# Reordering the first loads of a graph layer on two DMA queues, and splitting pieces finer up to step 23

### Which function is being tuned?

```python
h = jnp.maximum(_layernorm(x, axis=-1), 0.0)
support = jnp.matmul(h, W)
out = jax.nn.relu(jnp.matmul(adj, support) + b)
return x + out
```

### Which lines change?

SyncE's queue now takes all of step 0 but its second piece, and both pieces of step 1, in order. ScalarE's queue keeps only step 0's second piece and the x tiles 1 to 3 and 4 to 7. From step 8 to step 23 a step comes in three pieces of two blocks in place of two pieces of three blocks. The rectifying of h is done after the last piece where a step has three, after the first where it has two. W and b are loaded at step 30 (before: at step 7), and split at steps 36 and 38 (before: 9 and 13).

```diff
--- before.py
+++ after.py
@@ -34,7 +34,7 @@
 
 FOUR_PASS = 2
 
-NARROW_UNTIL = 8
+NARROW_UNTIL = 24
 WARMING = 8
 X_SLOTS = 4
 Z_SLOTS = 2
@@ -258,10 +258,9 @@
 
             sp.dma_start(x_sb[:, 0, 0:P], x_batches[0]).then_inc(x_first_landed, 16)
 
-            for t in range(FOUR_PASS):
-                for i in range(0, len(split_of(t)), 2):
-                    load_piece(t, i)
-            for t in range(FOUR_PASS, ALL_STEPS):
+            for i in (0, 2, 3):
+                load_piece(0, i)
+            for t in range(1, ALL_STEPS):
                 if t == 2:
                     load_x(3)
                 if mean_at(t) is not None:
@@ -274,7 +273,7 @@
                     sp.wait_ge(low_ready, halved(t - RAW_SLOTS))
                 for i in range(len(split_of(t))):
                     load_piece(t, i)
-                if t == 7:
+                if t == 30:
                     sp.dma_start(W_sb[:, :], W).then_inc(params_landed, 16)
                     sp.dma_start(bias[:, :], b).then_inc(params_landed, 16)
                 n = drained_at(t, 0)
@@ -362,13 +361,12 @@
 
             act.wait_ge(warm_ready, 1)
             nc.scalar.activation(unread[:, :], warm[:, 0:1], ACT.Square)
-            for j, (t, i) in ((1, (0, 1)), (2, (0, 3)), (None, (1, 1))):
-                act.dma_start(raw[:, t, columns_of(t, i)], adj_piece(t, i)).then_inc(raw_landed[t][i], 16)
-                if j is not None:
-                    first, end = BATCHES[j]
-                    at = first % 4 * P
-                    act.dma_start(x_sb[:, x_slot(j), at:at + (end - first) * P], x_batches[j]) \
-                       .then_inc(x_landed[x_slot(j)], 16)
+            act.dma_start(raw[:, 0, columns_of(0, 1)], adj_piece(0, 1)).then_inc(raw_landed[0][1], 16)
+            for j in (1, 2):
+                first, end = BATCHES[j]
+                at = first % 4 * P
+                act.dma_start(x_sb[:, x_slot(j), at:at + (end - first) * P], x_batches[j]) \
+                   .then_inc(x_landed[x_slot(j)], 16)
             for t in range(FOUR_PASS, ALL_STEPS):
                 if t >= HIGH_SLOTS + FOUR_PASS:
 
@@ -379,11 +377,11 @@
                     act.wait_ge(raw_landed[t % RAW_SLOTS][i], landed(t, i))
                     nc.scalar.activation(high[:, t % HIGH_SLOTS, cols], raw[:, t % RAW_SLOTS, cols],
                                          ACT.Copy).then_inc(high_ready, 1)
-                    if i == len(split_of(t)) - 2 and rectified_at(t) is not None:
+                    if i == (0 if t >= NARROW_UNTIL else len(split_of(t)) - 1) and rectified_at(t) is not None:
                         rectify(rectified_at(t))
                 if squares_at(t) is not None:
                     square(*squares_at(t))
-                if t == 9:
+                if t == 36:
                     act.wait_ge(params_landed, 32)
                     nc.scalar.activation(W_high[:, :], W_sb[:, :], ACT.Copy).then_inc(W_high_ready, 1)
                 n = drained_at(t, 0)
@@ -533,7 +531,7 @@
                     nc.vector.tensor_tensor(h_low[:, 0:FOUR_PASS, :], h_first[:, :, :],
                                             h_high[:, 0:FOUR_PASS, :].bitcast(F32),
                                             ALU.subtract).then_inc(early_low, 1)
-                if t == 13:
+                if t == 38:
                     dve.wait_ge(W_high_ready, 1)
                     nc.vector.tensor_tensor(W_low[:, :], W_sb[:, :], W_high[:, :].bitcast(F32),
                                             ALU.subtract).then_inc(W_low_ready, 1)
```

### Where does the old version spend its time?

The page is one execution under the profiler, slowest core; times in us unless marked ns, Lnnn a source line. Parts: engine busy times, 40 slices in busy tenths (PEclk is TensorE's granted clock), DMA queues, the critical chain, the costliest instruction groups (busy, mean ns, idle before and its releaser), DMA issues.

```text
span 723.1 us, 7868 instructions
## 1 busy us (share of the span) xinstructions
PE 715.5 (99%) x3125; PEld 586.1 (81%) x3125; DVE 619.0 (86%) x371; ACT 513.7 (71%) x378; POOL 167.6 (23%) x99
## 2 busy tenths in 40 slices
PE   8999999999999999999999999999999999999997
PEld 4878888888888888888888888888888888888886
DVE  5989999989999888988789888888888888888894
ACT  2888888888887767756667766667676767767562
POOL 3326555444455202321011000000000000133123
PEclk9999999999999999999999999999999999999999
DMA  9999999999999999999999999999999999999992
GB/s 354 405 416 415 416 417 415 416 415 415 416 415 412 386 393 406 406 372 400 376 403 398 416 411 392 375 377 398 392 382 380 396 379 394 388 411 394 376 377 74
DMA packets 42805, 281.60 MB, mean 389 GB/s; under 512 B 4880, under 2 KB 5520, under 8 KB 29200
## 3 DMA queue, kind: packets, MB, share of 16 engines
q1 hardware_dynamic: 41904, 278.94, 96.5%
q10 hardware_dynamic: 864, 2.16, 0.8%
HBM read 276.89 MB, written 4.19 MB: 389 GB/s over the span
## 4 chain that ended last, share of the span: by engine, by line
PE 93%; DMA 5%; DVE 1%; ACT 0%; SPq 0%; issue 0%; ACTq 0%; DVEq 0%
PE banks L560 92%; DMA raw<-adj 5%; PE banks L587 0%; PE banks L588 0%; PE banks L586 0%; DVE low L518 0%; ACT high L380 0%; PE banks L602 0%; SPq L244 0%; ACT L364 0%; DVE x_sb L481 0%; DVE x_sb L489 0%; ACTq L370 0%; DVEq L150 0%; ACTq L379 0%
## 5 line engine op out<-in xcount | busy, mean ns | idle before, releaser
L518 DVE TENSOR_TENSOR low<-raw,high 128x1536 fp32r<-128x1536 f32 (+2 forms) x239 | 573.9, 2420 | 88.1 <-PE banks L560 76.4
L380 ACT ACTIVATE high<-raw 128x1536 fp32r<-128x1536 f32 (+2 forms) x239 | 479.6, 2017 | 189.9 <-DMA raw<-adj 166.1
L560 PE MATMUL banks<-high,h_high 128*128 128x512 f32 x1012 | 269.0, 390 | 0.6 <-ACT high L380 0.6
L560 PE MATMUL banks<-high,h_low 128*128 128x512 f32 x1012 | 268.4, 389 | 0.0
L560 PE MATMUL banks<-low,h_high 128*128 128x512 f32 x1012 | 268.0, 390 | 0.2 <-DVE low L518 0.2
L560 PEld LDWEIGHTS banks<-high,h_high 128*128 128x128 f32 x1012 | 189.8, 188 | 41.3 <-ACT high L380 1.2
L560 PEld LDWEIGHTS banks<-low,h_high 128*128 128x128 f32 x1012 | 189.6, 188 | 40.6 <-DVE low L518 1.4
L560 PEld LDWEIGHTS banks<-high,h_low 128*128 128x128 f32 x1012 | 189.9, 188 | 39.5
L331 POOL TENSOR_SCALAR x_sb<-x_sb,bias 128x512 f32<-128x512 f32 x16 | 52.7, 3297 | 420.1 <-DMA x_sb<-x_blocks 420.1
L322 POOL TENSOR_SCALAR z_sb<-x_sb,neg_mean,rstd 128x128 f32<-128x128 f32 x60 | 79.8, 1342 | 1.6
L307 POOL TENSOR_TENSOR rstd<-var_eps,minus_half 128x4 f32<-128x4 f32 (+2 forms) x17 | 34.5, 2028 | 122.7 <-DVE var_eps L423 112.4
(11 more groups left out here) (34 smaller groups left out, 49.9 us busy)
## 6 DMA issues: line engine op xcount, KB each, us to landing
raw<-adj SPq DMA_DIRECT2D x106, 1536.0 KB, 8.9
raw<-adj SPq DMA_DIRECT2D x113, 768.0 KB, 10.1
raw<-adj SPq DMA_DIRECT2D x20, 512.0 KB, 12.0
x_sb<-x_blocks SPq DMA_DIRECT2D x16, 256.0 KB, 8.4
out_blocks<-x_sb SPq DMA_DIRECT2D x15, 256.0 KB, 8.9
x_sb<-x SPq DMA_DIRECT2D x14, 256.0 KB, 11.6
raw<-adj SPq DMA_DIRECT2D x3, 256.0 KB, 6.6
raw<-adj ACTq DMA_DIRECT2D x1, 768.0 KB, 11.3
```

Source lines behind the costliest of these rows:

```text
L380: nc.scalar.activation(high[:, t % HIGH_SLOTS, cols], raw[:, t % RAW_SLOTS, cols], ACT.Copy).then_inc(high_ready, 1)
L518: nc.vector.tensor_tensor(low[:, t % LOW_SLOTS, cols], raw[:, t % RAW_SLOTS, cols], high[:, t % HIGH_SLOTS, cols].bitcast(F32), ALU.subtra ...
L560: return nc.tensor.matmul(banks[:, FIRST_BANK[g] + c, :], h[:, (t - FIRST_STEP[g]) * DEPTHS[g] + k, :], tile[:, slot, at:at + BANK], start ...
```

### What were the times without the change?

| | before |
|---|---|
| median of 3 runs | 725.02 us |
| profiled execution, its own time | 724.92 us |
| its span in the profile | 723.1 us |
| TensorE (PE) busy | 715.5 us (99%) |
| VectorE (DVE) busy | 619.0 us (86%) |
| ScalarE (ACT) busy | 513.7 us (71%) |
| GpSimd (POOL) busy | 167.6 us (23%) |
| DMA | 281.60 MB, mean 389 GB/s |

### Faster or slower?

About level: a run takes 0.39% less time than it did.

The changed kernel takes 722.39 us (median of 6 runs, 722.21 to 723.06), against 725.18 us for the kernel before (724.86 to 726.04, 6 runs): ratio 0.9961, 95% interval 0.995 to 0.9973. That is 2.8 us less, faster by 0.4%.

A forecast was written before the change was run, and what follows sets the result against it. TensorE was taken to bound the kernel, busy 715.5 of 723.1 us. Of its waits, 1.3 us of the first plus 0.1 us, 1.4 us in all, were to be won, giving 723.6 us, range 722.8 to 725.0 us.

The forecast's parts named there:

- the first wait: TensorE's 1.5 us wait for a piece of step 0 that ScalarE's queue had third; 1.3 us expected to go.
- ceiling: TensorE's idle time in steps 0 to 23, the most the change can win: 1.5, 0.6 and 0.2 us, together 2.3 us.
- The risk that was named: VectorE, 38.89 of 40 us busy in the stretch that gets the finer pieces, might be slowed by narrow subtractions.
- The rival that rested on this risk: VectorE handshake, 0.2 us a step, 16 steps: 3.2 us against 1.1 us slack; kernel ends at about 725.7 us.

### Why was the prediction right on the direction and missed the size?

The time fell by 2.8 us (725.18 to 722.39 us). Two causes are shown, one forecast and one not: a 1.34 us shorter chain up to the last store, mainly by the finer pieces, and a last store that lands 1.1 us sooner. The sum failed at the second, for which it held nothing, and that put the time below the range. More than half of the chance, 0.51, had also been put on a change within 0.2%, where 0.4% came.

- **Main cause, the finer pieces at step 8.** Stated beforehand: a piece of two blocks lands and is rounded 1.2 to 1.3 us earlier, and TensorE's chain ends 1.4 us earlier in all. Measured: ScalarE began the first piece of step 8 at 40.08 instead of 40.90 us (at 40.31 with the finer pieces alone) and needs 1.06 us for such a piece instead of 1.49, 1.25 us together; 22 matmuls around that step took 4.99 instead of 6.39 us; and the last store was issued 1.34 us earlier. With the pieces made finer and nothing else changed the kernel took 723.06 us, 2.2 us below before, the store included.
- **Wrong: "the first wait should nearly go, 1.3 of the 1.5 us".** In the changed kernel's trace step 0's last piece comes in time from SyncE's queue, but the third comes late: a wait of 1.5 us became one of 1.2 us. With the new order of loads alone there was no wait, and with the old order it varied from 0.2 to 1.5 us over six kernels, so one trace of each doesn't tell what the order does to it. Nor would the full 1.5 us have been worth anything. With that new order alone, TensorE opened step 2 0.69 us earlier, opened step 8 at 42.51 us against 42.44, and the kernel took 725.21 us against 725.25. From 12 to 40 us the DMA engines are busy all the time (share 1.03, 407 to 408 GB/s in the windows of before), so step 8's data land when they land, whatever TensorE did before. The Trainium skill says in "DMA: Bandwidth & Descriptors", section "Issuing engines are not separate DMA queues", that transfers started by different engines run on the same 16 DMA engines and interleave; the run with the new order alone agrees: the same bytes in another order, the same time.
- **The sum was right for a wrong reason.** The forecast took 1.3 us of the first wait and let the finer pieces save it from being lost at step 8. In fact the first wait gave nothing that lasted, and the 1.34 us are those of the finer pieces and of what was moved out of their way: 0.81 us with the finer pieces alone, 1.18 us with h_low behind a step's last piece as well, each by the issue of the last store (718.75 and 718.38 against 719.56 us). With W and b loaded late too, and the loads in the old order, it was 1.71 us (717.85). These are single executions: two kernels that differ in the first loads alone issued it 0.35 us apart (719.56 and 719.91 us).
- **Wrong: the "ceiling" of 2.3 us, the listed waits of TensorE.** Their list leaves out part of a wait, as a matmul's drawn end lies 0.16 us behind the start of the next, and it leaves out everything behind TensorE's last matmul. At step 8 the list named 0.8 us where 1.40 us were lost.
- **The missing term, 1.1 us at the very end.** The last half store lands 2.0 us after its issue where it took 3.1 us before. Neither the order of the loads nor the number of transfers on ScalarE's queue does that (3.1 us with 4 transfers, 2.0 us with 6). What does is the place of an 8 KB packet of VectorE's instructions. Before, the last one falls on the last packets of that store; the finer pieces add 16 subtractions to VectorE's program, and the packet is fetched between 700 and 704 us. With 16 tiny memsets added to VectorE in the kernel before, and all else as it was, the packet moved to 704 to 708 us, the store landed in 2.0 us, and the time fell from 725.28 to 724.54 us (ratio 0.9991, 0.9981 to 1.0: the interval reaches no change, so the landing in the trace says it more firmly than the time). With 16 tiny activations added to ScalarE the packet stayed at the end, the store took 3.1 us, and the time was 725.64 us. The Trainium skill, "Runtime: NRT & Kernel Launch", section "Instruction fetch mechanics", says that a sequencer fetches its next page by a DMA queue of its own while it executes, at a cost that is mostly hidden. In the trace the instruction packets come by two queues that carry nothing else, q8 (24 packets) and q14 (13), but packets of both VectorE and ScalarE are on q14: added instructions of either moved some of them. In the middle of the kernel the trace agrees with the hiding, as TensorE has no listed wait from step 9 to the end; at its end the fetch costs 1.1 us here. Why one packet of 8 KB delays the store by as much as 1.1 us was not tried. The trace of before shows where the time goes: two of the store's packets start at 721.60 us, just when the instruction packet ends, and of the sixteen signals by which the store reports its landing fifteen are there by 721.55 us and one comes at 722.64. With the new order alone (721.91 and 722.99) and with ScalarE's extra instructions (723.08 and 724.24) it is one of sixteen too; in the changed kernel all are there by 720.21. Why that one needs another 1.0 us behind the last packet stays open.
- **The risk that was named did not come.** Sixteen steps of narrow subtractions didn't slow the chain: from step 9 to the end TensorE has no listed wait. With the rectifying left between the pieces there was one, 0.3 us at step 10, and putting it last took that away. The rival that rested on this risk (0.2 us of handshake for VectorE at each narrow step) set the cost of sixteen steps, 3.2 us, against VectorE's slack in 40 us, 1.1 us. The sixteen steps take some 65 us, and there (41.4 to 106.7 us) VectorE was busy for 62.30 us before, a slack of 3.0 us, and for 62.52 us after: the finer pieces cost it next to nothing.
- **The range** ended at 722.8 us. Without the 1.1 us of the store the profiled execution would have taken 723.6 us, the forecast value. So the number missed by that term, while the 1.4 us that it did forecast came out by the wrong path told above.

### What carries over to other kernels?

Where the DMA engines are the limit, work brought forward ahead of a wait for data is given back at that wait; ask first what makes the late data usable sooner, and there the size of a piece (landing, rounding and subtraction of its last part) counted more here than the order of the queues (2.2 us against none). Compare the start times of the same matmul in two traces: it showed 1.40 us where the list of waits showed 0.8. And when two versions differ by about a microsecond, look at what lies behind the last issue: a few instructions more or less can move an instruction packet into or out of the last store, worth 1.1 us here and no merit of the change.

### What did the runs show of the hardware that was not expected?

- The landing time of the same 128 KB store, at the same place of the program, has two values: 3.1 us with an instruction packet of VectorE in flight (three kernels), 2.0 us without it (five kernels). Sixteen memsets more on VectorE, run between 340 and 402 us, switch it. In the late case fifteen of the store's sixteen signals come as early as ever and one 1.1 us behind them.
- TensorE restarts slowly: behind each of the two gaps at step 8 three matmuls took 0.80 us from start to start instead of 0.69.
- The wait for the first pieces isn't fixed by the program: with the same first loads in the same order TensorE waited 1.2 us for a piece in one kernel and not at all in another, and with the old order from 0.2 to 1.5 us in six. None of it reached the end, as step 8's data set the pace.
